# One stage for each of six transformer layers, and four reorderings in causal attention

**Profile.** The page is one execution under the profiler, slowest core; times in us unless marked ns, Lnnn a source line. Parts: engine busy times, 40 slices in busy tenths (PEclk is TensorE's granted clock), DMA queues, the critical chain, the costliest instruction groups (busy, mean ns, idle before and its releaser), DMA issues. The chain is left out here.

```text
span 5510.1 us, 168359 instructions
## 1 busy us (share of the span) xinstructions
PE 4792.3 (87%) x74640; PEld 2851.7 (52%) x74640; DVE 3755.1 (68%) x4672; ACT 3227.6 (59%) x3967; POOL 2068.5 (38%) x1534
## 2 busy tenths in 40 slices
PE   8768887996888689988999799988998899889997
PEld 5523334443333256654666366655665466646664
DVE  5567773332777478865887488847886688758885
ACT  5426664223566567665776477746776577647774
POOL 2430000004000055544555355525554455535552
PEclk9879998997899899999999899989999999989998
DMA  0021111001111111111111111101111111111111
GB/s 21 11 64 35 41 35 32 0 0 55 33 35 35 41 48 37 37 48 25 37 38 36 36 38 40 37 32 39 39 37 44 29 37 37 40 33 37 38 40 44
DMA packets 96366, 196.22 MB, mean 36 GB/s; under 512 B 27152, under 2 KB 45712, under 8 KB 93584
## 3 DMA queue, kind: packets, MB, share of 16 engines
q1 hardware_dynamic: 95632, 185.30, 13.1%
HBM read 63.57 MB, written 15.73 MB: 14 GB/s over the span
## 5 line engine op out<-in xcount | busy, mean ns | idle before, releaser
L1561 POOL TENSOR_TENSOR part_of_local<-part_of_local,sine_of_local 128x512 f32<-128x512 f32 x768 | 960.4, 1272 | 1074.4 <-DVE sine_of_local L1498 1074.4
L960 ACT ACTIVATE prob_of_ca<-ps 128x1024 f32<-128x1024 f32 (+3 forms) x768 | 596.5, 813 | 331.0 <-PE ps L834 228.8
L1568 POOL TENSOR_TENSOR part_of_local<-part_of_local,inverse_of_local 128x1024 f32<-128x1024 f32 x384 | 722.1, 1901 | 142.9 <-DVE inverse_of_local L1530 142.9
L1535 DVE TENSOR_REDUCE total_of_local<-prob_of_local 128x16 f32<-128x1024 f32 x192 | 234.3, 1220 | 422.1 <-ACT prob_of_local L1474 422.1
L1495 DVE TENSOR_TENSOR part_of_local<-ps,rope 128x1024 f32<-128x1024 f32 x384 | 466.5, 1215 | 58.4 <-ACT square_of_local L1442 58.4
L852 PE MATMUL ps<-keys_of_ca,queries_of_ca 64*128 64x512 bf16 (+3 forms) x1536 | 335.4, 346 | 182.0 <-DVE top_of_ca L992 69.6
L1498 DVE TENSOR_TENSOR sine_of_local<-ps,rope 128x1024 f32<-128x1024 f32 x384 | 466.2, 1214 | 0.0
L1344 PE MATMUL ps<-qkv,shifted 128*128 128x512 f32 x768 | 380.8, 618 | 78.7 <-ACT heads_out_of_local L1470 64.8
L1334 PE MATMUL ps<-qkv,shifted 128*128 128x512 f32 x768 | 392.9, 634 | 57.4 <-issue 33.8
L1420 PEld LDWEIGHTS ps<-prob_t_of_local,mixed_of_local 64*64 64x64 f32 x12288 | 339.0, 135 | 168.5 <-issue 158.7
L1420 PE MATMUL ps<-prob_t_of_local,mixed_of_local 64*64 64x32 f32 x12288 | 388.4, 221 | 17.3 <-issue 10.3
(11 more groups left out here) (207 smaller groups left out, 10082.7 us busy)
## 6 DMA issues: line engine op xcount, KB each, us to landing
mixed_of_local<-values_of_local SPq DMA_DIRECT2D x636, 128.0 KB
mixed_of_local<-values_of_local SPq DMA_DIRECT2D x264, 64.0 KB
queries_of_ca<-q_parts SPq DMA_DIRECT2D x384, 32.0 KB
keys_of_ca<-k_parts SPq DMA_DIRECT2D x384, 32.0 KB
qkv<-in_qkv SPq DMA_DIRECT2D x7, 1536.0 KB, 6.4
rope<-in_rope SPq DMA_DIRECT2D x7, 1024.0 KB, 8.8
q_parts<-parts_of_ci SPq DMA_DIRECT2D x16, 384.0 KB, 2.6
k_parts<-parts_of_ci SPq DMA_DIRECT2D x16, 384.0 KB, 2.5
```

The costliest lines, as they stand in the source:

```text
L960: nc.scalar.activation(prob[:, i % 2, 2 * two:2 * two + 2, j:], ps[:, 2 * two:2 * two + 2, j:], ACT.Exp, scale=scale).then_inc(raised, 1)
L1561: nc.gpsimd.tensor_tensor(out, out, sine[:, side, :, (1 - to) * half:(2 - to) * half], ALU.add).then_inc(rotated, 1)
L1568: nc.gpsimd.tensor_tensor(part[:, t % 2, side], part[:, t % 2, side], by, ALU.mult).then_inc(scaled, 1)
```

**Starting point.**

| what | value |
|---|---|
| median of three runs | 5512.2 us (5506.12 to 5514.61) |
| the profiled execution: time, and its span | 5511.92 us, 5510.1 us |
| granted TensorE clock, mean | 0.946 |
| TensorE, VectorE, ScalarE, GpSimd busy | 87%, 68%, 59%, 38% |
| clearing of the stacks on GpSimd (twice) | 249.24 to 272.50 us, 1305.70 to 1328.96 us |
| last layer: last addition of the attention begins, first gate matmul | 5409.19 us, 5422.86 us |

**Task.**

```python
def causal(x, w_qkv, w_proj):          # 16 heads of 8, 4 batches of 1024 tokens, 128 channels
    q, k, v = split(x @ w_qkv)
    return softmax(mask(q @ k.T * scale)) @ v @ w_proj

def layer(x, i):                       # six of them, 16 heads of 64
    x = attn_layer(shift_tokens(x), Wqkv[i], q_scale[i], k_scale[i], Wo[i]) + x
    return ffn_layer(shift_tokens(x), ln_g[i], ln_b[i], W1[i], b1[i], W2[i], b2[i]) + x

def attn_layer(x, Wqkv, qs, ks, Wo):
    q, k, v = split(x @ Wqkv)
    q, k = rotate(l2norm(q) * qs), rotate(l2norm(k) * ks)
    return local_attention(q, k, v) @ Wo      # windows of 32, each sees itself and the one before

def ffn_layer(x, g, bln, W1, b1, W2, b2):
    xn = (x - mean(x)) / sqrt(var(x) + 1e-5) * g + bln
    a, gate = split(xn @ W1 + b1)             # 2 x 341
    return a * gelu(gate) @ W2 + b2
# the whole: norm, tile attention s, g = silu(causal attention + experts), x += s * g,
#            norm, causal attention s, g = silu(six layers), x += s * g
```

**Patch.** Six things. (1) The stacks are cleared once, at the start of the tile attention. (2) In the rotated causal inputs GpSimd's subtraction for a side comes one iteration later. (3) SyncE in the causal attention places, collects and loads the next stack ahead of the fold, and spreads the inverse in the next group. (4) The steps that finish a batch come later in the groups. (5) The attention and feed-forward of a layer are one stage with shared buffers and other PSUM banks. Token shifts of chunks 0 to 6 run inside the attention's steps, the last one behind them; mean and variance of chunks 0 to 2 are laid into the last steps. (6) The next layer's weights are fetched once the last projection is done.

```diff
@@ tile_attention, GpSimd (the call in layernorm is removed)
+                clear_stacks(pool, nc, cleared, stacks, zeros)
                 for s in range(NT):
@@ causal_inputs, GpSimd
-                for i in range(SIDES + 1):
+                for i in range(SIDES + 2):
                     if rotated and i < SIDES:
                         add(i)
-                    if i:
-                        leave_low(i - 1)
+                    if i >= 2:
+                        leave_low(i - 2)
@@ causal_attention
-FINISH = {(0, 5): ("invert", 0), (1, 4): ("mix", 0), (1, 6): ("mix", 1)}
+FINISH = {(0, 9): ("invert", 0), (1, 9): ("mix", 0), (2, 9): ("mix", 1)}
@@ causal_attention, SyncE
                     sp.dma_start(folded[:, :], totals.rearrange("h (a n) -> (h a) n", n=P)).then_inc(totals_in, 16)
+
+                def spread_inverse(b):
                     sp.wait_ge(inverted, b + 1)
...
                 for G in range(ALL):
-                    if G and G + 2 < ALL:
-                        sp.wait_ge(scored, 2 * NU * G)
-                        load_stack(sp, loaded[(G + 2) % RING_CA], stacks, zeros, q_parts, k_parts, G + 2)
                     if G + 1 < ALL:
                         place(G + 1)
+                    if G and G % GROUPS == 0:
+                        spread_inverse(G // GROUPS - 1)
                     collect(G)
+                    if G + RING_CA < ALL:
+                        sp.wait_ge(scored, 2 * NU * (G + 1))
+                        load_stack(sp, loaded[G % RING_CA], stacks, zeros, q_parts, k_parts, G + RING_CA)
                     if G % GROUPS == GROUPS - 1:
                         fold(G // GROUPS)
+                spread_inverse(B - 1)
@@ layer, SyncE
+                sp.wait_ge(projected, NT)
+                for to, of in next_fetches:
+                    sp.dma_start(to, of).then_inc(next_in, 16)
@@ layer, TensorE; last(do) runs do at t == NT - 1
-                steps((make_q, 0), (make_k, 0), (turn_q, 1), (project, 3), (turn_k, 1), (turn_p, 2), (score, 1),
-                      (make_v, 0), (weigh, 2))
+                steps((make_q, 0), (make_k, 0), (turn_q, 1), (project, 3), (last(lambda: turn(1)), 2), (turn_k, 1),
+                      (turn_p, 2), (score, 1), (last(lambda: turn(0)), 1), (make_v, 0), (weigh, 2),
+                      (last(lambda: turn(2)), 2))
                 back(0)
@@ layer, ScalarE
+                def shift_low(t):
+                    if t % 4 == 3 and t < NT - 1:
+                        act.wait_ge(added, t + 1)
+                        low(t // 4, False)
+                def first_roots():
+                    square_of(1)
+                    norm_roots(0)
-                steps((square_q, 0), (square_k, 0), (out_q, 1), (out_k, 1), (out_p, 2), (roots, 0), (out_v, 0),
-                      (raise_p, 1), (out_o, 2))
+                steps((square_q, 0), (square_k, 0), (out_q, 1), (out_k, 1), (out_p, 2), (last(first_roots), 2), (roots, 0),
+                      (out_v, 0), (raise_p, 1), (last(lambda: square_of(0)), 1), (out_o, 2), (shift_low, 4))
                 square_of(2)
+                norm_roots(1)
+                act.wait_ge(added, NT)
+                low(NCH - 1, False)
+                norm_out(0)
@@ layer, VectorE
-                steps((rotate_q, 0), (lengths, 0), (rotate_k, 0), (maxima, 1), (shift, 1), (invert, 0), (add, 3),
-                      (totals, 1), (even, 1))
+                steps((rotate_q, 0), (lengths, 0), (rotate_k, 0), (maxima, 1), (shift, 1), (last(first_centre), 1),
+                      (invert, 0), (add, 3), (totals, 1), (even, 1), (last(second_centre), 1), (last(third_centre), 2))
@@ layer, GpSimd
+                def shift_up(t):
+                    if t % 4 == 3 and t < NT - 1:
+                        pool.wait_ge(added, t + 1)
+                        pool.wait_ge(k_scaled, min(t + 4, NT))
+                        up(t // 4, False)
+                        pool.wait_ge(ups, t // 4 + 1)
-                steps((lambda t: rotate(t, 0, q_parts, q_rotated), 0), (lambda t: rotate(t, 1, k_parts, k_rotated), 0),
+                steps((shift_up, 4), (lambda t: rotate(t, 0, q_parts, q_rotated), 0), (lambda t: rotate(t, 1, k_parts, k_rotated), 0),
                       (lambda t: scale(t, 0, q_rotated, q_scaled), 0), (lambda t: scale(t, 1, k_rotated, k_scaled), 0))
+                pool.wait_ge(k_scaled, NT)
+                norm_scale(0)
```

More of the change, by code:

```diff
@@ L260, in tile_task, with tile_attention @@
     return (b, "mix", 0) if at == TILES - 1 else (b - 1, "mix", 1) if b else None
-def tile_attention(nc, ps, k, w, xn, out):
+def tile_attention(nc, ps, k, w, xn, out, stacks, zeros):
     scale = float(1.0 / np.sqrt(C))
@@ L907, in between @@
                 def between(G, i, slot):
+                    if (i, slot) == (ROWS_UNIT + 1, 0) and G + 1 < ALL:
+                        turn_rows(G + 1)
                     if finishing(G, i, slot):
                         finish(G // GROUPS - 1, *finishing(G, i, slot))
-                    if (i, slot) == (ROWS_UNIT + 1, 0) and G + 1 < ALL:
-                        turn_rows(G + 1)
                     for m in maxima_at(G, i, slot):
@@ L1241, in wait_past, with layer @@
         eng.wait_ge(sem, count)
-def local_attention(nc, ps, k, w, xs, cur, fetches):
-    with Stage(nc, "local") as st:
+FIRST_ROOTS = ((0,), (1, 2), tuple(range(3, NCH)))
+LEFT_BANK, DOWN_BANK = 3, 5
+TURN_BANK, BACK_BANK = 7, 2
+def layer(nc, ps, k, w, xs, cur, fetches, w1, w2, b1, small, next_fetches):
+    units = [(c, f) for c in range(NCH) for f in range(NCHUNKS)]
+    LATE = FIRST_ROOTS[2][0]
+    HALF = C // 2
+    with Stage(nc, "layer") as st:
         square = st.sb("square", [P, 2, HEADS, DH])
@@ L1291, in local_attention, with four, group_of, cells @@
         tokens = lambda t: slice(t * P, (t + 1) * P)
+        whole = lambda t, at: t[:].rearrange("p s h d -> p (s h d)")[:, at * CH:(at + 2) * CH].rearrange("p (s n) -> p s n", s=2)
+        centred = part[:].rearrange("p s q h d -> p (s q h d)").rearrange("p (t n) -> p t n", n=P)
+        squares, normed, gate, product = whole(sine, 0), whole(sine, 2), whole(square, 0), whole(square, 2)
+        sums, norm_total, norm_root = st.sb("sums", [P, NT]), st.sb("norm_total", [P, NT]), st.sb("norm_root", [P, NT])
+        lows, ups, turned, summed_up, centres = (st.sem(n) for n in ("lows", "ups", "turned", "summed_up", "centres"))
+        squared, spread, norm_evened, norm_rooted, norm_inverted = (st.sem(n) for n in ("squared", "spread", "norm_evened", "norm_rooted", "norm_inverted"))
+        norm_scaled, backs, outs = (st.sem(n) for n in ("norm_scaled", "backs", "outs"))
+        lefts, gates, gelus, gated, net_summed, done = (st.sem(n) for n in ("lefts", "gates", "gelus", "gated", "net_summed", "done"))
+        next_in, roped = st.sem("next_in"), st.sem("roped")
+        def four(c):
+            return slice(4 * c, 4 * c + 4)
+        def group_of(c):
+            return [c in group for group in FIRST_ROOTS].index(True)
+        def cells(g):
+            return slice(4 * FIRST_ROOTS[g][0], 4 * FIRST_ROOTS[g][-1] + 4)
+        def last(do):
+            return lambda t: do() if t == NT - 1 else None
         def mix_count(t):
@@ L1431, in project, with turn @@
                     last.then_inc(projected, 1)
-                pe.wait_ge(cleared, 2)
-                steps((make_q, 0), (make_k, 0), (turn_q, 1), (project, 3), (turn_k, 1), (turn_p, 2), (score, 1),
-                      (make_v, 0), (weigh, 2))
+                def turn(c):
+                    pe.wait_ge(lows, c + 1)
+                    pe.wait_ge(ups, c + 1)
+                    if c:
+                        pe.wait_ge(centres, c)
+                    for t in range(4):
+                        a = c * CH + t * P
+                        last = nc.tensor.transpose(ps[:, TURN_BANK, t * P:(t + 1) * P], xs[:, a:a + P], k["ident"][:, :])
+                    last.then_inc(turned, 1)
@@ new lines, in back, with down @@
+                def back(c):
+                    pe.wait_ge(norm_scaled, c + 1)
+                    if c:
+                        pe.wait_ge(outs, c)
+                    for t in range(4):
+                        last = nc.tensor.transpose(ps[:, BACK_BANK, t * P:(t + 1) * P], centred[:, 4 * c + t, :], k["ident"][:, :])
+                    last.then_inc(backs, 1)
+                def down(u):
+                    c, f = units[u]
+                    m = DCH[f][1]
+                    pe.wait_ge(gated, u + 1)
+                    if f == 0 and c == 1:
+                        pe.wait_ge(added, NT)
+                    if f == 0 and c >= 2:
+                        pe.wait_ge(done, c - 1)
+                    nc.tensor.matmul(ps[:, DOWN_BANK + c % 2, :], w2[0:m, f, :], product[0:m, u % 2, :], start=f == 0,
+                                     stop=f == NCHUNKS - 1).then_inc(net_summed, 1)
@@ new lines, in _ @@
+                pe.wait_ge(cleared, 2)
```

(172 more changed lines are left out.)

206 lines of the change are left out of this document (9 added, 197 removed).

**Outcome.** The kernel now needs 3.4% less time.

The changed kernel takes 5325.9 us (median of 4 runs, 5321.14 to 5329.7) against 5512.8 us (4 runs): ratio 0.9663, interval 0.9646 to 0.9679. That is 187 us less, where 110 were forecast. Its profiled span is 5325.3 us.

The account below looks back on a forecast made before the run. The prediction took each of four changed places to be bounded by something else; clearing -37, rotated causal inputs -14, causal attention -18 and layers -41 sum to -110 us, or 5402 us, between 5370 and 5440.

Parts of the forecast that it names:

- Causal attention: In the causal attention, stack loads going ahead of the fold free six of eight places where TensorE waited 23.8 us: -18 us.
- The gap in a layer: Between the attention's last addition and first gate matmul, 13.4 us, only some 2.5 us of the norm stay: -11 per layer.
- The tail of the attention: In each layer's last three attention steps, the norm's work lengthens the exp-projection chain by some 2 us.
- The shift copies: In each layer's attention, seven copies ahead of ScalarE's square delay VectorE by 0.4 us each, 3 us.
- The layers' sum: Over the six layers, gap, tail and shift copies together give -6 to -7 each, about -41 us.
- The clearing: Stacks cleared in the tile attention, not ahead of both causal inputs: removed 40, added 3, so -37 us.
- The rotated causal inputs: GpSimd's subtraction, laid one side later, finds its copy done; a side falls from 3.9 to about 3 us: -14 us.
- The strongest way to end slower: 42 shift copies stall the attention loop 3 us each, early norm saves nothing net: 5570 us; chance of slower 0.03.

**Why the prediction had the direction right and the size wrong.**

The kernel went from 5512.8 to 5325.9 us; 5402 were forecast, 5370 at the lowest. The main cause of the gain is two stretches of nearly equal worth. One is the gap between attention and feed-forward, in which the norm stood exposed (-73 us in the six layers by the trace, 72 of them in the gap). The other is the slow groups behind each fold in the two causal attentions (-72 us); a fold is the round trip of the softmax totals through DRAM, once in four groups, and the mixes are the two projections that finish a batch behind it. With the norm alone put back behind the attention the kernel took 5376.7 us, 51 more; with the old load order and the early inverse 5375.7, 50 more; with the early mixes 5347.3, 21 more. Step by step:

- **Causal attention, forecast -18, measured -72. This is the step that failed.** It priced the loads behind the fold by the one wait that names them: 18 of its 23.8 us in both attentions. But the group behind a fold took 36.0 us where an ordinary one takes 28.55, 7.5 more. The trace of the kernel before divides all but 0.1 of them: 1.3 us behind VectorE's inverse, which stood between its maxima, 4.6 in the named wait, and 1.5 in the 3.4 us that follow this pause, in which the granted clock was 0.50 and not 1.00. Two more of the groups behind a fold in that attention took 36.4 and 35.9 us, those of the second 36.9 to 37.7. With loads and inverse put back together the first took 36.1 us again, and in that attention the named wait was 11.7 us for 23.3 lost. The distance between equal events of two groups would have shown it ahead.
- **The later mixes were left out of the sum.** A group's loop has twelve units. The mixes move from units whose exponentials are 1024 wide to one where they are 768 wide, and into two groups instead of one; which of the two helps was not tried. The group with both took 32.7 us; after, 0.3 us over two groups is left of both effects. With the mixes alone put back a pair of groups took 3.8 us more and the kernel 21 us more.
- **The gap in a layer, forecast -11 each, measured -11.9** in the last layer (13.7 to 1.8 us) and -72.2 in all six: right in mechanism and near in size. With the norm behind the attention it is 10.9 us.
- **The tail of the attention, forecast +2 each.** From the last score's matmuls to the last addition it grew from 18.2 to 19.1 us in the mean of six layers. With the norm behind the attention it is 17.1, so the early norm does cost 2.0 us there, as forecast; what else in the change made the tail 1.1 us shorter stays open. From the first matmul to the last addition, six attentions are 3.7 us longer, 0.6 each.
- **The shift copies, forecast +3 for each layer, cost nothing.** The reasoning took ScalarE's square to release VectorE. In a step with a copy the square ends at 4855.8, but VectorE is busy with the softmax's scaling until 4856.2, and starts the rotation on time; ScalarE's own wait for TensorE shrinks from 1.16 to 0.65 us. From the first addition to the last scores the six attentions took 2561.5 us before and 2561.1 after. ScalarE and VectorE in a step with a copy:

```profile
4854.26 0.62 ACT L1584 ACTIVATE shifted<-cur 64x512 f32<-64x512 f32 x1
4854.78 1.00 ACT L1539 ACTIVATE square_of_layer<-ps 128x1024 f32<-128x1024 f32 x1
4856.43 1.03 ACT L1543 ACTIVATE square_of_layer<-ps 128x1024 f32<-128x1024 f32 x1 [0.65 <-PE ps L1392]
```

```profile
4855.02 1.23 DVE L1695 TENSOR_TENSOR prob_of_layer<-prob_of_layer,total_of_layer 128x1024 f32<-128x1024 f32 x1
4856.17 1.22 DVE L1647 TENSOR_TENSOR part_of_layer<-ps,rope 128x1024 f32<-128x1024 f32 x1
```

- **TensorE's clock behind the gap was left out.** In the first 8 us from the first gate matmul the granted clock was 0.81 before and is 1.00 after, and the feed-forward of the last layer is 1.5 us shorter, those of all six together 6.1. With the norm behind the attention the granted clock was 0.63 there.
- **The layers' sum.** The forecast's own terms, -11, +2 and +3, make -6 for a layer and -36 for six; -41 was put down. Against -36 the gap gave 6 us more, tail and copies cost 26 less, the feed-forward gave 6, and the passages from layer to layer cost 2 more.
- **The clearing, forecast -37, measured -31.** The norms gave back some 40 us (20.6 with the convolution, 19.0 in the other), but the tile attention grew by 8.6 us, not 3. The forecast set the clearing's 23.3 us against 20.2 us of idle time, of which 4.3 lie before the stage starts; so the first weighing came 7.6 us late, not 4, and this was never caught up. With the clearing cut in pieces between the weighings, 8.0 of the 8.6 came back.
- **The rotated causal inputs, forecast -14, measured -6.8.** A side fell from 3.9 to 3.1 us, as forecast. But SyncE issues 26 loads of a stack among the stores, from 303.0 to 313.8 us. At the old pace ScalarE waited 3.4 us for a free buffer behind these loads, at the new one it waits 8.3, 4.9 more of the 7 missed; where the other 2 go was not isolated. ScalarE's timeline after shows the wait:

```profile
316.55 0.63 ACT L593 ACTIVATE parts_of_ci<-value_of_ci 128x512 bf16<-128x512 f32 x1 [8.30 <-DMA q_parts<-parts_of_ci]
```

- **The strongest way to end slower**, copies that stall the attention loop by 3 us each, did not happen: they cost nothing.

Added up, the misses are -54 in the causal attentions, -32 in the layers (-37 against the terms, +5 by the slip in the sum), -2 in the second inputs, +7 in the first and +6 in the clearing: -75 of the 77 us between forecast and result.

**What to carry to other kernels.**

In a loop with a steady period, price an irregular step by how much longer its turn is than an ordinary one (here 36.0 and 32.7 against 28.55 us), not by the wait that carries its name: of 7.4 us that one group fell behind, 4.6 were the named wait, and 1.5 came after it at the lower clock. Where one engine issues all transfers in program order, as SyncE does here, put the bulk load that is needed next ahead of any step that waits for a round trip. Before charging an inserted instruction to the loop, look what its successor really waited for: seven copies of 0.6 us went in free, while 23 us of memsets ahead of the first use, in 20 us of idle time of which 16 were usable, cost 8.6.

**What the runs showed of the hardware.**

VectorE's small scalings stood still beside GpSimd's memsets, its other small instructions did not. VectorE's and then GpSimd's timeline in the tile attention after:

```profile
46.73 1.86 DVE L415 TENSOR_SCALAR shift_of_ta<-top_of_ta 128x8 f32<-128x8 f32 x1
48.47 1.22 DVE L423 TENSOR_REDUCE total_of_ta<-prob_of_ta 128x8 f32<-128x1024 f32 x1
...
55.17 0.17 DVE L425 TENSOR_TENSOR total_of_ta<-total_of_ta,ratio_of_ta 128x8 f32<-128x8 f32 x1
...
55.56 0.15 DVE L427 TENSOR_SCALAR norm_of_ta<-norm_of_ta 128x1 f32<-128x1 f32 x1
...
55.95 1.94 DVE L429 TENSOR_SCALAR ratio_of_ta<-ratio_of_ta,norm_of_ta 128x8 f32<-128x8 f32 x1
```

```profile
54.21 3.65 POOL L492 MEMSET keys_of_ca<- 2x2048 bf16 x2
```

The 128x8 scaling of 0.23 us took 1.94 and ended at 57.89, with the memset at 57.86. The 128x1 one, the reductions and the tensor-by-tensor product kept their times. The Trainium skill, "SBUF — State Buffer", section "Who interferes with whom", states that `tensor_scalar` can enter a mode that takes the port pair shared with GpSimd and is then blocked for GpSimd's whole instruction, that reductions never are, and that a VectorE instruction with two SBUF inputs contends only with a GpSimd instruction that reads SBUF. The trace agrees on all three: 1.94 against 0.23 us, 1.22 unchanged, 0.17 unchanged beside a memset. In the rotated causal inputs, beside GpSimd's addition, which reads, VectorE's subtraction of two SBUF tiles took 1.65 instead of 0.69 us:

```profile
293.44 1.26 POOL L619 TENSOR_TENSOR value_of_ci<-value_of_ci,sine_of_ci 128x512 f32<-128x512 f32 x1
293.61 1.65 DVE L577 TENSOR_TENSOR rest_of_ci<-value_of_ci,parts_of_ci 128x512 f32<-128x512 f32 x1 [0.95 <-POOL parts_of_ci L623]
...
296.71 0.69 DVE L577 TENSOR_TENSOR rest_of_ci<-value_of_ci,parts_of_ci 128x512 f32<-128x512 f32 x1
...
296.82 1.71 POOL L619 TENSOR_TENSOR value_of_ci<-value_of_ci,sine_of_ci 128x512 f32<-128x512 f32 x1 [0.55 <-DVE sine_of_ci L568]
```

Which of the two pays changes with the order: in the first pair GpSimd's addition starts 0.17 us ahead and keeps its 1.26 us. In the second VectorE's subtraction starts 0.11 us ahead and keeps its 0.69, and the addition takes 1.71.

A memset of two partitions costs what one of 128 does: 3.65 us for two of 2x2048, 1.80 to 1.81 for one of 128x2048. The narrow ones are 11 of the clearing's 23.3 us.
